# A fixed order for the last four feed-forward tiles of a gated cross-attention block, with a three-pass rounding

**Trace summary.** How to read it: one execution, slowest core, us unless ns; L and a number is a source line. 1 busy time by engine, 2 the same in 40 slices (tenths; PEclk the granted TensorE clock), 3 DMA queues, 4 the chain that set the end, 5 groups by cost and what they waited for, 6 DMA issues and landing times.

```text
span 1129.9 us, 20968 instructions
## 1 busy us (share of the span) xinstructions
PE 951.9 (84%) x7706; PEld 392.6 (35%) x7706; DVE 862.9 (76%) x1450; ACT 657.5 (58%) x1343; POOL 312.8 (28%) x336
## 2 busy tenths in 40 slices
PE   4588788888999989998989999999899899984344
PEld 2233333333333333333434333333334343432222
DVE  7778788887777978787777877787978786437775
ACT  2156566677656666666656666666666665763322
POOL 3011333333101414132323232231414132443212
PEclk9998899999899999999999999999999999996766
DMA  7962422132582221215812121109521110000000
GB/s 149 141 181 65 123 60 81 54 93 57 124 119 59 67 68 30 59 40 122 126 44 68 59 58 40 49 22 168 83 69 30 29 41 10 2 10 10 10 10 19
DMA packets 157230, 74.87 MB, mean 66 GB/s; under 512 B 111096, under 2 KB 142920, under 8 KB 157128
## 3 DMA queue, kind: packets, MB, share of 16 engines
q1 hardware_dynamic: 155240, 67.70, 27.8%
q0 software_dynamic: 1760, 5.77, 1.8%
q10 hardware_dynamic: 128, 0.07, 0.0%
HBM read 43.28 MB, written 4.19 MB: 42 GB/s over the span
## 4 chain that ended last, share of the span: by engine, by line
PE 42%; DVE 39%; issue 11%; ACT 4%; POOL 3%; DVEq 0%; POOLq 0%; ACTq 0%
DVE mch L1063 18%; PE ps L860 13%; PE ps L836 8%; PE ps L881 6%; PE ps L779 5%; PE ps L904 3%; DVE ff L979 2%; DVE ff L975 2%; PE ps L784 2%; DVE ff L983 2%; ACT pr L629 1%; DVE upd L1106 1%; DVE cmb L1096 1%; PE ps L842 1%; DVE ff L1139 1%
## 5 line engine op out<-in xcount | busy, mean ns | idle before, releaser
L629 ACT ACTIVATE pr<-ps 128x512 f32<-128x512 f32 (+4 forms) x832 | 397.1, 530 | 226.3 <-PE ps L842 111.5
L1063 DVE TENSOR_REDUCE mch<-ps 128x2 f32<-128x1024 f32 (+4 forms) x416 | 432.9, 1055 | 62.8 <-PE ps L779 30.5
L860 PE MATMUL ps<-pr,vf 128*33 128x512 f32 (+4 forms) x1664 | 380.5, 537 | 0.0
L836 PE MATMUL ps<-qst,kst 97*64 97x512 f16 (+4 forms) x1600 | 250.3, 370 | 7.2 <-ACT pr L629 4.9
L779 PE MATMUL ps<-kTh,qTh 32*128 32x512 f16 (+4 forms) x832 | 155.3, 371 | 68.1 <-DVE mch L1063 45.7
L779 PEld LDWEIGHTS ps<-kTh,qTh 32*128 32x128 f16 x832 | 39.5, 91 | 282.3 <-DVE mch L1063 112.8
L836 PEld LDWEIGHTS ps<-qst,kst 97*64 97x64 f16 (+1 forms) x1600 | 77.4, 111 | 96.5 <-ACT pr L629 56.7
L860 PEld LDWEIGHTS ps<-pr,vf 128*33 128x33 f32 (+1 forms) x1664 | 86.7, 113 | 56.4 <-issue 4.3
L1139 DVE SCALAR_TENSOR_TENSOR ff<-ps,scs,wsb 128x352 f32<-128x352 f32 x56 | 32.6, 583 | 62.8 <-PE ps L881 62.8
L446 POOL TENSOR_TENSOR t_q<-ff 128x768 bf16<-128x768 f32 (+1 forms) x24 | 40.4, 1682 | 95.2 <-DVE ff L983 95.2
L881 PE MATMUL ps<-wgu,t_T 128*64 128x352 bf16 x768 | 65.2, 312 | 0.0
(11 more groups left out here) (149 smaller groups left out, 1164.2 us busy)
## 6 DMA issues: line engine op xcount, KB each, us to landing
kst<-kTh SPq DMA_DIRECT2D x128, 100.1 KB, 2.2
ksrc<-in_ctx SPq DMA_DIRECT2D x16, 768.0 KB
vf<-in_ctx SPq DMA_DIRECT2D x48, 256.0 KB, 5.5
kst<-kTl SPq DMA_DIRECT2D x64, 100.1 KB, 2.2
xs<-in_x SPq DMA_DIRECT2D x16, 256.0 KB, 4.2
qst<-qTh SPq DMA_DIRECT2D x128, 32.0 KB, 1.9
near<-in_ctx SPq DMA_DIRECT2D x4, 1024.0 KB, 6.9
out<-xs SPq DMA_DIRECT2D x16, 256.0 KB, 2.0
```

Of the source, the lines that this page charges most:

```text
L629: nc.scalar.activation(pr[0:kn, n % NP, q0:S], ps[0:kn, j, q0:S], ACT.Exp, scale=SCALE).then_inc(ex_done, 1)
L836: last = nc.tensor.matmul(ps[a:e, j, q0:S], kst[s][0:ST, r, k0 + a:k0 + e], qst[s][0:ST, r, q0:S], start=True, stop=(t < DT))
L860: nc.tensor.matmul(ps[64 * j:64 * j + VW, 2 + pp % 2, q0:S], vf[0:kn, t, h, :], pr[0:kn, n % NP, q0:S], start=(t == 0), stop=(t == NT - 1) ...
L1063: nc.vector.tensor_reduce(mch[:, qt, 2 * hp:2 * hp + 2, c], both[:, :, 0:k1 - k0], AX.X, ALU.max).then_inc(dve_free, 1)
```

**Old kernel.**

| | before |
|---|---|
| time, median of 3 runs | 1131.89 us (1131.4 to 1132.5) |
| the profiled execution's own time | 1131.63 us |
| its span in the profile | 1129.9 us |
| TensorE busy | 951.9 us (84%) |
| VectorE busy | 862.9 us (76%) |
| ScalarE busy | 657.5 us (58%) |
| GpSimd busy | 312.8 us (28%) |
| the chain that ended last | TensorE 42%, VectorE 39%, issue 11%, ScalarE 4% |

**Computes.**

```python
x = x + tanh(g_xattn) * mha(layernorm(x), ctx, ctx)
x = x + tanh(g_ffn) * ffn(layernorm(x))

def ffn(x):                           # 2048 rows of 512
    qx, sx, sc = reorder_quantize(x, up_idx)
    g = qlinear(qx, sx, sc, w_gate)   # 1408 columns
    u = qlinear(qx, sx, sc, w_up)
    t = silu(g) * u
    qt, st, sct = reorder_quantize(t, down_idx)
    return qlinear(qt, st, sct, w_down)

def reorder_quantize(x, idx):
    scale = max(abs(x)) / (448 * 6)
    xr = (x / scale)[:, idx]
    scale_x = max(abs(xr), axis=1) / 448
    return fp8_e4m3(xr / scale_x), scale_x, scale
```

**Patch.** Four things change together.

- The last four tiles no longer follow the list of steps. Each stage gets a fixed position, the same for every tile, 20 positions apart; each engine goes through the positions in order. Normalizing stands at position 0, row statistics at 40, row rounding at 80, so the rows of later tiles are made long before their products.
- Tile 11 begins 4 steps sooner, and its later stages are closed up, so that it ends in the sixth step after the attention instead of the fifteenth.
- The row statistics of the last sequence are taken for each head group when it is done, and joined at the end.
- Rounding takes three passes on VectorE and GpSimd instead of four, in all sixteen tiles: ScalarE writes the scaled absolute value in an added pass beside the scaled value, the multiply makes a rounder from it, and addition and subtraction follow. The weights keep the four passes.

```diff
+    MIN_SIZE, SIZE_ROUND = 2.0 ** -6 * (1.0 + 2.0 ** -16), 2.0 ** 20 - 1.0
...
+    END = LAST + 8
 
     def tile_base(n):
-        return STEPS * (n + NG) + 15 if n < TAIL else LAST + 7 + 13 * (n - TAIL)
...
+        return STEPS * (n + NG) + (15 if n < TAIL - 1 else 11)
+
+    def close_step(k):
+        return k if k <= 7 else 7 + (k - 6) // 2 if k <= 17 else k - 5
...
+    PERIOD, NORM_ROWS, ROW_STATS, SCALE_ROWS, ROUND_ROWS, TURN_ROWS, KEEP_ROWS = 20, 0, 40, 54, 80, 80, 90
+    UP, GATE, BEND, GATE_UP, HIDDEN = (82, 84, 84, 89), (106, 108, 110, 113), (103, 103, 106, 106), (97, 98, 111, 112), (109, 113, 113, 113)
+    HIDDEN_STATS, SCALE_HIDDEN, ROUND_HIDDEN, TURN_HIDDEN, KEEP_HIDDEN = 115, (115, 120), (126, 127), 116, 128
+    DOWN, OUT, ADD_OUT = 122, 137, 136
+    TAIL_END = 138 + PERIOD * (QT - 1)
+
+    def tail_at(at):
+        return [(n, at - PERIOD * (n - TAIL)) for n in range(TAIL, TILES)]
...
         def scale_rows(act, n):
-            xc, v = rows_of(n)[0:2]
+            xc, v, m = rows_of(n)[0:3]
             act.wait_ge(rscale_ready, n + 1)
+            nc.scalar.activation(m, xc, ACT.Abs, scale=scs[:, n % QT, 2:3]).then_inc(rows_sized, 1)
             nc.scalar.activation(v, xc, ACT.Copy, scale=scs[:, n % QT, 2:3]).then_inc(rows_scaled, 1)
...
         def scale_hidden(act, n, half_of):
...
+            if n >= 1 and half_of == 0:
+                act.wait_ge(qt_ready, 2 * (before_in_set(n) + 1))
+            nc.scalar.activation(m, v, ACT.Abs, scale=scs[:, n % QT, 6:7]).then_inc(hidden_sized, 1)
             nc.scalar.activation(v, v, ACT.Copy, scale=scs[:, n % QT, 6:7]).then_inc(hidden_scaled, 1)
...
+        def scale_size(s, m):
+            s.step(nc.vector.tensor_scalar(m, m, MIN_SIZE, SIZE_ROUND, ALU.max, ALU.mult))
...
+        def last_stats(dve, s, g, qt):
+            b = B - 1
+            dve.wait_ge(xs_done, (b * NG + g + 1) * PAIRS)
+            s.step(nc.vector.bn_stats(part[:, qt, g, :], xs[:, b % 3, qt, g * P:(g + 1) * P]))
...
         def hidden_round(dve, s, n, half_of):
             v, m = t_v[tile_set(n)][:, H_COLS[half_of]], t_m[tile_set(n)][:, H_COLS[half_of]]
+            dve.wait_ge(hidden_sized, 2 * n + half_of + 1)
+            scale_size(s, m)
             dve.wait_ge(hidden_scaled, 2 * n + half_of + 1)
-            if n >= 1 and half_of == 0:
-                dve.wait_ge(qt_ready, 2 * (before_in_set(n) + 1))
-            take_exponent(s, v, m)
-            make_rounder(s, m)
             add_rounder(s, v, m).then_inc(qt_added, 1)
...
+            for at in range(TAIL_END):
+                for n, k in tail_at(at):
+                    if k == ROW_STATS:
+                        rows_stats(dve, s, n)
+                    if k == ROUND_ROWS:
+                        rows_round(dve, s, n)
+                    for c in range(GC):
+                        if k == GATE[c]:
+                            gate_scaled(dve, s, n, c)
...
+                    if k == OUT:
+                        out_scaled(dve, s, n)
```

More of the change, by code:

```diff
@@ L80, in flamingo_gated_block @@
     TILE_STEPS = 27
+    END = LAST + 8
     def tile_base(n):
-        return STEPS * (n + NG) + 15 if n < TAIL else LAST + 7 + 13 * (n - TAIL)
[L86 to L92, removed]
-    def tiles_at(at):
-        return ([(n, at - tile_base(n)) for n in range(TILES) if ROWS_AT < at - tile_base(n) < TILE_STEPS]
-                + [(n, at - rows_base(n)) for n in range(TILES) if 0 <= at - rows_base(n) <= ROWS_AT])
+        return STEPS * (n + NG) + (15 if n < TAIL - 1 else 11)
+    def close_step(k):
+        return k if k <= 7 else 7 + (k - 6) // 2 if k <= 17 else k - 5
+    def tiles_at(at):
+        wide = [(n, at - tile_base(n)) for n in range(TAIL - 1) if 0 <= at - tile_base(n) < TILE_STEPS]
+        return wide + [(TAIL - 1, k) for k in range(TILE_STEPS) if close_step(k) == at - tile_base(TAIL - 1)]
+    PERIOD, NORM_ROWS, ROW_STATS, SCALE_ROWS, ROUND_ROWS, TURN_ROWS, KEEP_ROWS = 20, 0, 40, 54, 80, 80, 90
[5 more added lines that the diff above has]
+        return [(n, at - PERIOD * (n - TAIL)) for n in range(TAIL, TILES)]
     def before_in_set(n):
@@ L162, in flamingo_gated_block @@
                 numbered("weight", j)
+    for at in range(TAIL_END):
+        for n, k in tail_at(at):
+            if k == TURN_ROWS:
+                numbered("rows", n)
+            for c in range(GC):
+                if k == UP[c]:
+                    numbered("up", n, c)
+            if k == TURN_HIDDEN:
+                numbered("hidden", n)
+            if k == DOWN:
+                numbered("down", n)
     with ExitStack() as ctx:
@@ L205, in flamingo_gated_block @@
         stat = sb("stat", [P, QT, 6])
+        part = sb("part", [P, QT, NG, 6])
         mv, mvf = sb("mv", [P, QT, 2]), sb("mvf", [P, QT, 2])
@@ L291, in flamingo_gated_block @@
             sem(n) for n in ("hscale_ready", "hidden_scaled", "qt_added", "qt_ready", "qtT_mm", "dn_mm"))
+        rows_sized, hidden_sized = sem("rows_sized"), sem("hidden_sized")
         y_done, out_st = sem("y_done"), [sem(f"out_st{t}") for t in range(QT)]
@@ L533, in _ @@
                 for n, k in tiles_at(at):
-                    if k == 4 and n < TAIL:
+                    if k == 4:
                         round_rows(pool, n)
@@ L537, in _ @@
                         gate_up(pool, n, UP_AT.index(k - 1))
-                    if k in (20, 21) and n < TAIL:
+                    if k in (20, 21):
                         round_hidden(pool, n, k - 20)
-                    if k == DOWN_AT + (n >= TAIL):
+                    if k == DOWN_AT:
                         add_hidden(pool, n)
@@ L550, in _ @@
                         gather_rows(pool, j + NR)
+            for at in range(TAIL_END):
+                for n, k in tail_at(at):
+                    for c in range(GC):
+                        if k == GATE_UP[c]:
+                            gate_up(pool, n, c)
+                    if k == ADD_OUT:
+                        add_hidden(pool, n)
         def weight_scale(act, j):
@@ L670, in scale_hidden @@
         def scale_hidden(act, n, half_of):
-            v = t_v[tile_set(n)][:, H_COLS[half_of]]
+            v, m = t_v[tile_set(n)][:, H_COLS[half_of]], t_m[tile_set(n)][:, H_COLS[half_of]]
             act.wait_ge(hscale_ready, n + 1)
+            if n >= 1 and half_of == 0:
+                act.wait_ge(qt_ready, 2 * (before_in_set(n) + 1))
+            nc.scalar.activation(m, v, ACT.Abs, scale=scs[:, n % QT, 6:7]).then_inc(hidden_sized, 1)
             nc.scalar.activation(v, v, ACT.Copy, scale=scs[:, n % QT, 6:7]).then_inc(hidden_scaled, 1)
@@ L721, in _ @@
                         turn_rows(act, n)
-                    if k in UP_AT and n < TAIL:
+                    if k in UP_AT:
                         take_up(act, n, UP_AT.index(k))
@@ L734, in _ @@
                         weight_scale(act, j)
+            for at in range(TAIL_END):
+                for n, k in tail_at(at):
+                    if k == NORM_ROWS:
+                        norm_rows(act, n)
+                    if k == SCALE_ROWS:
+                        scale_rows(act, n)
+                    if k == KEEP_ROWS:
+                        turn_rows(act, n)
+                    for c in range(GC):
+                        if k == BEND[c]:
+                            bend_gate(act, n, c)
+                    for half_of in range(2):
+                        if k == SCALE_HIDDEN[half_of]:
+                            scale_hidden(act, n, half_of)
+                    if k == KEEP_HIDDEN:
+                        turn_hidden(act, n)
         def free_slot(pe, job):
@@ L960, in _ @@
                         weight_turn(pe, j)
+            for at in range(TAIL_END):
+                for n, k in tail_at(at):
+                    if k == TURN_ROWS:
+                        rows_turn(pe, n)
+                    for c in range(GC):
+                        if k == UP[c]:
+                            up_turn(pe, n, c)
+                    if k == TURN_HIDDEN:
+                        hidden_turn(pe, n)
+                    if k == DOWN:
+                        down_turn(pe, n)
         class Steps:
@@ L1032, in out_stats, with last_variance @@
             row_stats(s, b, qt)
+        def last_stats(dve, s, g, qt):
+            b = B - 1
+            dve.wait_ge(xs_done, (b * NG + g + 1) * PAIRS)
+            s.step(nc.vector.bn_stats(part[:, qt, g, :], xs[:, b % 3, qt, g * P:(g + 1) * P]))
+        def last_variance(dve, s):
+            s.settle()
+            dve.nop(nofuse=True)
+            for qt in range(QT):
+                s.step(nc.vector.bn_aggr(mvf[:, qt, :], part[:, qt, :, :].rearrange("p g n -> p (g n)")))
+            s.settle()
+            nc.vector.tensor_scalar(ve[:, :], mvf[:, :, 1], EPS, None, ALU.add).then_inc(varf_ready, 1)
         def out_variance(dve, s, b):
@@ L1124, in rows_round @@
             _, v, m, _, _ = rows_of(n)
+            dve.wait_ge(rows_sized, n + 1)
+            scale_size(s, m)
```

(27 more changed lines are left out.)

**After the run.** Faster: a run takes 2.4% less time than it did.

The changed kernel takes 1104.9 us (median of four runs, 1104.15 to 1106.8); the kernel before takes 1132.2 us. The ratio is 0.976, with a 95% interval of 0.9745 to 0.9779: 27.3 us less.

The account below looks back on a forecast made before the run. The prediction held that no engine is full in the four-tile tail, where the rest is waiting inside one tile's chain. Sum: 1131.9 - 9 (tail start) - 12 (periods) - 1 (main loop) = 1110 us, 8 times in 10 between 1099 and 1122.

Parts of the forecast that it names:

- the main loop nets minus 1 us: Twelve earlier tiles, over the attention: VectorE loses about 1.5 us each, ScalarE gains about 2.4; net minus 1 us.
- The strongest way to the other side: ScalarE's doubled passes delay TensorE's score matmuls 2.4 us in eleven tiles, tail gains only 20: near 1138 us; slower 0.08.
- The start of the tail gains 10 us, and tile 11 inside the attention costs 1: Last attention update to first gate scaling: 23.6 us becomes about 13.5, about 1 charged for tile 11's products; minus 9 us.
- The period falls from 22.5 to 18.5, three periods give 12 us: Tail, one tile's statistics to the next's: rounding fills another tile's gate waits, 22.5 us becomes 18.5; three periods, minus 12.
- The last tile's drain stays as it is: End of the tail: the last tile's own drain was to stay unchanged, with no term in the sum.

**Why the prediction was right, and where its terms were not.**

The forecast was 1110 us, from 1099 to 1122; measured were 1104.9 us. The direction and the range held, but that the sum was so near is partly luck: one term was 13 us too small and another 8 too large, and the two errors largely cancel.

**The main cause.** Nearly two thirds of the gain come from the shorter rounding, mostly inside the attention, where VectorE's maximum, for which TensorE waits, comes sooner by the pass that is gone. They do not come from the new order of the tail. With the three-pass rounding put alone into the old kernel, the time fell from 1132.3 to 1114.6 us, 17.7 less; with the new order alone, and four passes, it fell to 1126.2 us, 6.2 less. Both together gave 27.3. The parts of the new order (the tail's positions, tile 11's sooner start, the early row statistics) were not all tried apart.

**The step that failed most: "the main loop nets minus 1 us".** For the twelve tiles laid over the attention it set 1.5 us of VectorE saved in each against 2.4 us of added ScalarE work, and put the net near nothing without working it out. The two sides are far from equal. At the thirtieth of its 32 output updates the changed kernel's attention was 14.3 us ahead of the old one's: mostly 1.30 us for each tile, out of 1.53 us of VectorE work removed (masks of 0.42, 0.55 and 0.56 us); 1.6 of the 14.3 us go with a stretch of low clock that the old kernel had and the new one had not. With four passes put back in tiles 0 to 11 alone, 15.9 us came back; in that run's profiled execution two stretches of low clock make up 1.6 and about 2.6 us. An extra VectorE mask that changes no value, with ScalarE's passes kept, cost 18.6 us. Between these two runs, ScalarE's added passes cost some 1 to 3 us in all: the times differ by 2.7 us, the traces of the tiles by 0.9, or by 2.5 with the first stretch of low clock taken out. The trace of before had shown this. TensorE's weight loads waited 40.6 us in 400 behind VectorE's maximum, while ScalarE's exponentials themselves waited 99.0 us for scores:

```profile
ACT pr L629 <- PE ps L842: 52.9, 53, 2.4
ACT pr L629 <- PE ps L836: 46.1, 61, 2.1
```

Work on the first engine was on the path, and work on the second mostly filled waits. The prediction named the 40.6 us and did not carry them into the sum.

**The strongest way to the other side: "TensorE waits the whole 2.4 us in eleven tiles"** for ScalarE's added passes, and the kernel gets slower. It fell by the same runs: some 1 to 3 us in all, instead of 26. ScalarE also loaded its function table twice, as before, 1.28 us each; no load came with the new absolute-value passes. The Trainium skill, "ScalarE: Activation LUTs", section "Table sets: the hidden batching unit", says that cheap functions, abs among them, are in every set; the trace agrees, with two loads in both kernels.

**"The start of the tail gains 10 us, and tile 11 inside the attention costs 1".** The first half was nearly right: from the last attention update to the first gate scaling 24.1 us became 16.0, 8.1 less. The price was not 1 but 7.3 us: the lead of 14.3 us fell to 7.1 in the last two updates. So this term came to about 1 us in the end instead of 9. The early row statistics had a small price of their own, which the sum left out: 0.46 us after each of two head groups, by the run with the new order and four passes. With tile 11 begun at its old step, and the rest as changed, the kernel took 1104.1 us, the same as with the change. What was missed is the order on each engine. TensorE stood at tile 11's transposes, which waited for rounding, with the last attention output ready behind them; and VectorE stood at tile 11's output scaling in front of the last statistics. Putting those attention stages first took the kernel to 1100.8 us, 4.1 less. That run exchanged both pairs at once, so it does not say how much each gave; how much of the 7.3 us is ScalarE's scaling in front of the last exponentials was not tried alone.

**"The period falls from 22.5 to 18.5, three periods give 12 us".** The mechanism was right and both sizes were off by a little. From the first to the last hidden maximum of the tail, 63.7 us became 49.3: 21.3 a period before, as the 22.5 that were read are the first period alone, and 16.4 after, 14.4 us less in all; the new order without the shorter rounding gave 10.6 of them. VectorE is busy 13.9 us in 17 of them, so what is left of waiting is some 3 us a period. **"The last tile's drain stays as it is"** missed by 1.8 us (16.8 to 18.6): the last tile's rounding now stands behind the scaling of the tile before it, whose down product took 4.75 us at a granted clock of 0.53 and ended late. In the chain of waits of the kernel after (start us, us, what ran):

```profile
1081.85 4.75 PE ps L951 x22
...
1086.69 0.76 DVE kst L1255
...
1087.53 1.50 POOL xs L471
```

VectorE began the last tile's rounding only at 1087.4, 3.5 us after that tile's hidden maximum at 1083.9 (1.7 us before the change). Then its addition over 768 columns, 0.96 us elsewhere, took 1.83 beside GpSimd's add to the output. Together that is 2.7 us more, of which the two masks that are gone (0.56 and 0.48 us) give back 1.0. From the first gate scaling to the end, 12.3 us were gained in all, where 12 were forecast.

**What to carry to other kernels.**

When work moves from one engine to another, price the two sides apart: ask for each engine who waits for it, and whether it waits itself. Here 1.53 us of VectorE passes a tile cost 1.30, and 2.4 us of ScalarE work a tile cost 0.1 to 0.2. When a stage is moved next to the end of a phase, read the order on every engine in turn: an instruction that waits holds back whatever stands behind it, also the last piece of the critical phase (4.1 us here).

**What the runs showed of the hardware.**

A VectorE pass can take several times its length beside GpSimd. In the changed kernel the size pass over 640 columns, 0.49 us in tile 12 and later, took 2.04 us at 1003.21, while GpSimd's subtraction ran from 1003.10 to 1004.91:

```profile
1003.10 1.81 POOL L466 TENSOR_TENSOR t_q<-ff 128x768 bf16<-128x768 f32 x1 [4.75 <-DVE ff L1044]
1003.21 2.04 DVE L1040 TENSOR_SCALAR ff<-ff 128x640 f32<-128x640 f32 x1 [0.20 <-ACT ff L703]
...
1071.35 1.51 POOL L471 TENSOR_TENSOR xs<-xs,ff 128x512 f32<-128x512 f32 x1 [5.38 <-DVE ff L1255]
1071.84 1.84 DVE L1044 TENSOR_TENSOR kst<-kst 128x768 f32<-128x768 f32 x1
```

The second pair shows it again: the addition over 768 columns, 0.96 us elsewhere, took 1.84 beside GpSimd's add to the output. The Trainium skill, "SBUF — State Buffer", section "SBUF: two separate sides", says that VectorE, in a two-port mode or with two inputs in SBUF, and GpSimd share a pair of ports as a lock held for a whole instruction, so that the later one blocks. The trace agrees: both long passes end somewhat less than one plain pass after GpSimd's end (0.34 and 0.82 us after it). What the time would gain without these overlaps was not tried.

TensorE's granted clock also fell for a moment in the middle of the attention, to 0.83 in ten microseconds (a mean between its two levels, 1.2 and 2.4 GHz), in the kernel before and in both runs with four passes in tiles 0 to 11; TensorE had been busy 8.6 of the ten microseconds before, by the run with four passes in tiles 0 to 11. With three passes, and with the extra mask, the clock stayed at 1.00 in the same stretch. In the run with four passes in tiles 0 to 11 it fell again near the attention's end, to 0.81 from 995 to 1000 us, where TensorE was busy 2.8 of the five microseconds, and to 0.51 from 1000 to 1005, where it was busy throughout; the changed kernel had 1.00 at the same place. What set these episodes off is left open; the first is worth 1.6 us and the second about 2.6.
